# Order of the work at both ends of the first attention: roots between gathers, one pair alone in turn 0, the last outputs turned over before the second features

## What was changed

The setup gathers pair 0 alone. The first attention then gathers pairs 1, 2 and 3 in its head, each as two tiles, a reciprocal root, and six tiles, with the embedding of the next pair behind it. Turn 0 is taken out of the loops of VectorE and ScalarE: all four maxima and exponentials of pair 0 come before the statistics of pair 1. On TensorE the second pair's tokens come after the scores of the first. At the other end TensorE does the second features of pair 5 before the scores are applied for pair 7, then turns over the output of pair 7, and then does the second features of pair 6; ScalarE copies in that order.

```diff
@@ setup, GpSimd
-            for tile in range(4 * T):
+            for tile in range(2 * T):
                 nc.gpsimd.indirect_dma_start(
...
-            pool.wait_ge(gathered, 4 * T * 16)
+            pool.wait_ge(gathered, 2 * T * 16)
@@ attention0, GpSimd
             def gather(n, tiles):
-                if n >= 6:
+                if n >= 5:
                     pool.wait_ge(embedded, n - 3)
...
             def embed(n):
-                if n >= 2:
-                    pool.wait_ge(gathered[n % 4], (n + 2) // 4 * 16 * TILES)
+                if n:
+                    pool.wait_ge(gathered[n % 4], (n + 3) // 4 * 16 * TILES)
...
             embed(0)
-            embed(1)
-            reciprocal_root(0, var1, rstd1, 0)
-            reciprocal_root(0, var1, rstd1, 1)
-            gather(2, range(TILES))
-            embed(2)
-            gather(3, range(TILES))
+            for n in range(3):
+                gather(n + 1, range(2))
+                reciprocal_root(0, var1, rstd1, n)
+                gather(n + 1, range(2, TILES))
+                if n < 2:
+                    embed(n + 1)
             for n in range(PAIRS):
...
-                if n + 2 < PAIRS:
+                if n and n + 2 < PAIRS:
                     reciprocal_root(0, var1, rstd1, n + 2)
@@ attention0, VectorE
             stats1(0)
             norm1(0)
+            for k in range(T):
+                maxima(0, k)
             stats1(1)
-            maxima(0, 0)
-            maxima(0, 1)
-            for n in range(PAIRS):
+            norm1(1)
+            scale_values(0)
+            maxima(1, 0)
+            maxima(1, 1)
+            stats1(2)
+            for n in range(1, PAIRS):
...
-                if n:
-                    add_outputs(n - 1)
-                    stats2(n - 1)
+                add_outputs(n - 1)
+                stats2(n - 1)
@@ attention0, TensorE
             def tokens_first(n):
                 pe.wait_ge(oT_sb, n + 1)
-                if n == PAIRS - 1:
-                    pe.wait_ge(x2T_sb, 2 * n)
-                elif n >= 2:
+                if n >= 2:
                     pe.wait_ge(x2T_sb, 2 * n - 2)
...
             def second_features(n):
                 pe.wait_ge(x2_ready, n + 1)
-                if n == PAIRS - 2:
+                if n == PAIRS - 1:
                     pe.wait_ge(x2T_sb, 2 * n)
                 else:
-                    pe.wait_ge(h_added, min(n + 2, PAIRS))
+                    pe.wait_ge(h_added, n + 2)
...
             for n in range(PAIRS):
-                if n + 1 < PAIRS:
+                if n and n + 1 < PAIRS:
                     tokens(n + 1)
                 score(n, 2)
                 score(n, 3)
                 if n:
                     tokens_first(n - 1)
+                else:
+                    tokens(1)
+                if n == PAIRS - 1:
+                    second_features(n - 2)
...
                 apply(n)
-                if n >= 2:
+                if 2 <= n < PAIRS - 1:
                     second_features(n - 2)
                 if n + 1 < PAIRS:
                     project_values(n + 1)
+            tokens_first(PAIRS - 1)
             second_features(PAIRS - 2)
-            tokens_first(PAIRS - 1)
             second_features(PAIRS - 1)
@@ attention0, ScalarE
             copy_xT(0)
             copy_mixT(0)
-            for n in range(PAIRS):
+            for k in range(T):
+                weigh(0, k)
+            copy_xT(1)
+            copy_mixT(1)
+            for n in range(1, PAIRS):
                 weigh(n, 0)
...
-                if n:
-                    copy_oT(n - 1)
+                copy_oT(n - 1)
...
             copy_x2T(PAIRS - 3)
+            copy_oT(PAIRS - 1)
             copy_x2T(PAIRS - 2)
-            copy_oT(PAIRS - 1)
             copy_x2T(PAIRS - 1)
```

## What the kernel has to compute

```python
def reference(x, ...):
    h = _L0_tok_ref(x, L0_tok_W)                 # row of a table per token, zero where the id is 0
    h = h + _L0_attn_ref(_layernorm(h), Wq, Wk, Wv)
    h = h + _L0_ffn_ref(_layernorm(h), ...)      # experts, routed by the mean of each sequence
    h = h + _L1_attn_ref(_layernorm(h), ...)     # 8 heads, the 32 largest scores kept
    h = h + _L1_ffn_ref(_layernorm(h), ...)
    return h

def _L0_attn_ref(x, Wq, Wk, Wv):
    Q, K, V = x @ Wq.T, x @ Wk.T, x @ Wv.T
    scores = einsum('bqd,bkd->bqk', Q, K) / sqrt(D)
    attn = softmax(scores, axis=1)               # over the queries
    return einsum('bqk,bkd->bqd', attn, V)
```

## The kernel as it stood

| | |
|---|---|
| median of 3 executions | 2627.88 us (2627.0 to 2628.93) |
| the profiled execution | 2626.45 us |
| its span in the trace | 2624.7 us |
| busy over the span | PE 79%, VectorE (DVE) 90%, ScalarE (ACT) 67%, GpSimd (POOL) 70% |
| setup, up to the first operation of the first attention | 0 to 27.23 us |
| first attention, up to its last copy out of PSUM | 27.23 to 215.2 us |

### Profiler output for the unedited kernel

The page is one execution under the profiler, slowest core; times in us unless marked ns, Lnnn a source line. Parts: engine busy times, 40 slices in busy tenths (PEclk is TensorE's granted clock), DMA queues, the critical chain, the costliest instruction groups (busy, mean ns, idle before and its releaser), DMA issues. The chain is left out here.

```text
span 2624.7 us, 49110 instructions
## 1 busy us (share of the span) xinstructions
PE 2076.5 (79%) x11402; PEld 1223.0 (47%) x11402; DVE 2369.2 (90%) x8957; ACT 1753.2 (67%) x3285; POOL 1842.8 (70%) x2818
## 2 busy tenths in 40 slices
PE   3773748888888888888888888888888888888687
PEld 1221325555555555555555555555555555554444
DVE  3662969999999999999999999999999999999554
ACT  2342427777777777777777777777777777777455
POOL 6721437777777777777777777777777777777333
PEclk9886869999999999999999999999999999999899
DMA  1000100000000000000000000000000000000122
GB/s 36 16 1 12 21 8 10 10 10 10 10 10 10 10 10 10 10 10 11 10 10 10 10 10 10 10 10 10 10 10 12 10 10 10 10 10 8 45 67 50
DMA packets 58192, 36.59 MB, mean 14 GB/s; under 512 B 37832, under 2 KB 48588, under 8 KB 58157
## 3 DMA queue, kind: packets, MB, share of 16 engines
q1 hardware_dynamic: 55235, 33.53, 5.6%
q0 software_dynamic: 2048, 2.10, 0.4%
q10 hardware_dynamic: 874, 0.58, 0.1%
HBM read 13.91 MB, written 2.10 MB: 6 GB/s over the span
## 5 line engine op out<-in xcount | busy, mean ns | idle before, releaser
L1022 PE MATMUL c_ps_o<-c_expT,c_vals 128*33 128x128 f32 x5120 | 657.1, 276 | 324.8 <-ACT c_expT L1124 317.7
L1022 PEld LDWEIGHTS c_ps_o<-c_expT,c_vals 128*33 128x33 f32 x5120 | 519.9, 111 | 611.4 <-ACT c_expT L1124 585.9
L1200 POOL TENSOR_TENSOR c_masked<-c_scores,c_masked 128x516 f32<-128x516 f32 x512 | 655.6, 1280 | 3.0 <-ACT c_masked L1114 3.0
L1114 ACT ACTIVATE c_masked<-c_scores,c_shift 128x516 f32<-128x516 f32 x512 | 370.7, 724 | 427.2 <-POOL c_shift L1193 427.2
L1003 PE MATMUL c_ps_s<-c_kT,c_qT 128*128 128x512 f32 x1024 | 551.8, 621 | 10.0 <-ACT c_kT L1086 1.3
L1272 DVE MATCH_REPLACE8 c_left<-c_largest,c_left 128x274 f32<-128x274 f32 x1024 | 436.9, 427 | 0.0
L1274 DVE MAX8 c_largest<-c_left 128x8 f32<-128x274 f32 x1024 | 436.1, 426 | 0.0
L1187 POOL TENSOR_TENSOR c_lesser<-c_both,c_greater 128x258 int32<-128x258 int32 x512 | 375.5, 733 | 68.1 <-DVE c_greater L1235 2.4
L1119 ACT ACTIVATE c_masked<-c_masked,c_shift 128x516 f32<-128x516 f32 x512 | 370.8, 724 | 41.1 <-POOL c_masked L1200 41.0
L1193 POOL TENSOR_TENSOR c_shift<-c_largest,c_factors 128x2 f32<-128x2 f32 x512 | 151.9, 297 | 327.4 <-DVE c_largest L1276 327.4
L1124 ACT ACTIVATE c_expT<-c_ps_t 128x640 f32<-128x640 f32 x512 | 357.4, 698 | 3.1 <-PE c_ps_t L1012 3.1
(11 more groups left out here) (183 smaller groups left out, 2643.7 us busy)
## 6 DMA issues: line engine op xcount, KB each, us to landing
c_x_in<-normedT SPq DMA_DIRECT2D x128, 128.0 KB
d_w_routed<-in_w_routed SPq DMA_DIRECT2D x64, 129.0 KB, 2.0
c_w_qk<-w_qk SPq DMA_DIRECT2D x128, 16.2 KB
c_vals<-mem_v SPq DMA_DIRECT2D x128, 0.5 KB
out<-d_result SPq DMA_DIRECT2D x8, 256.0 KB, 2.6
c_w_vm<-w_vm SPq DMA_DIRECT2D x64, 18.3 KB
e_w<-in_w_b SPq DMA_DIRECT2D x32, 32.5 KB, 1.8
hidden<-in_table,token_ids POOLq DMA_INDIRECT x64
```

Source lines behind the costliest of these rows:

```text
L1022: last = nc.tensor.matmul(ps_o[0:HV, j * P:(j + 1) * P], vals[u][:, c, :], expT[j % 2][:, c, :], start=(c == 0), stop=(c == T))
L1114: nc.scalar.activation(masked[j % 2][:, :], scores[u][:, j, :], ACT.Relu, scale=-STEEP, bias=shift[:, j, 1:2]).then_inc(dropped, 1)
L1200: nc.gpsimd.tensor_tensor(masked[j % 2][:, :], scores[u][:, j, :], masked[j % 2][:, :], ALU.subtract) \
```

## Measured

About level: a run takes 0.13% less time than it did.

The changed kernel takes 2624.03 us (2622.05 to 2628.18, median of 20 executions); the kernel before takes 2627.74 us (2625.96 to 2629.47, 20 executions of the same series). The ratio is 0.9987, with a 95% interval of 0.9981 to 0.9993: about 3.7 us faster.

A forecast was written before the change was run, and what follows sets the result against it. The prediction took GpSimd to bound the kernel at the head; 1 us from the head and 5 from the closing chain made 6, and 2627.9 - 6 = 2621.9 us. It predicted 2621.8 us, between 2618 and 2625.5.

The forecast's parts named there:

- the earlier start is worth next to nothing: Attention's head: starting 10 us earlier removes no gather, so nearly all goes into a longer wait for pair 3's root.
- the four waits that it named: GpSimd, head: landing 1.55 us and second root about 3.5 us, against 0.9 and 3.7 us at the roots before.
- the strongest way to the other side: Head: pair 0's chain at slow clock holds GpSimd's second root 7 us more, giving 2628 us; same 0.41, slower 0.03.
- the closing chain moves up by 4.7 to 5.2 us: Attention's tail: copy, output, statistics, root and features come 4.7 us earlier, perhaps 5.2 with TensorE at its faster clock.
- the head gives 1 us: Second norm's root: VectorE follows it at about 92.6 instead of 93.59 us, 1 us saved and carried through later turns.
- the last one: Whole program: the attention's gain of 1 + 5 = 6 us is subtracted in full from 2627.9, giving 2621.9 us.

## Review

### Why the forecast of 6 us less held in direction and range, and 3.7 us came

**The main cause** of the 3.7 us is the order at the end of the attention. The program before made ScalarE copy two sets of second features before the last output, though that output had been ready for 4.7 us, and everything that remained (output, statistics, root, normalising, features) hung on it. With the new end alone, and the old start and head, the kernel took 3.9 us less (ratio 0.9985, 0.9976 to 0.9994); with the new start and head alone 0.9 us less, which its interval (0.9987 to 1.0005) does not tell from nothing.

**That the earlier start is worth next to nothing, right.** Setup hands over 10.2 us earlier because GpSimd issues eight gathers fewer there, but the same eight come back in the attention's head. GpSimd's list of work up to the embedding of pair 4 holds the same 40 gathers, and that embedding started at 77.33 us where it had started at 76.78; the forecast had said 0.7 us later, though the four waits that it named come to 0.45 (1.55 and 3.5, less 0.9 and 3.7). Pair 3's root, which VectorE needs to normalise that pair, stands behind it, so VectorE, 14 us ahead at pair 2, waited 12.02 us at pair 3. That GpSimd's order took the time was shown by reordering its loop, with no work taken away, so that pair 3's root stands ahead of ten gathers and an embedding instead of behind them: pair 3 was normalised at 73.60 us instead of 85.34, the attention ended at 199.01 us instead of 208.70, and the kernel took 2613.47 us, 15.1 below before. The later roots and the saving of tokens moved in the same run, so their shares are not told apart. What the forecast had named as the strongest way to the other side, that pair 0's own chain holds the second root by 7 us more, did not come: GpSimd waited 3.07 us there in one trace and 3.83 in another, where 3.5 were forecast.

The Trainium skill's page "GPSIMD Engine Reference", section Key points, calls GpSimd the only option for indirect DMAs. The traces agree as far as they go: all 64 gathers of either kernel were issued there. No run here tried another engine.

**That the closing chain moves up by 4.7 to 5.2 us, right.** The copy of the last output began 0.05 us behind its application instead of 4.73 us, and the turning over behind it took 0.66 us instead of 1.11, as the granted clock stood at 1.00 (2.4 GHz) there instead of 0.50: together 5.1 us. In a second trace of the unchanged kernel the copy waited 5.18 us, which would make it 5.6.

**That the head gives 1 us, only partly.** The forecast took it from 1.7 us by which the root was done before VectorE used it. The first use of the second norm's root came 1.1 us earlier in the first pair of traces, as forecast (92.47 us for 93.59). But in a second trace the unchanged kernel had it at 92.33 us, 0.03 us behind the root, and the changed one at 93.00. The forecast took a value of one execution as fixed. What can be said is that the last application ended 199.4 us in on average before and 198.8 after, a difference that is smaller than that between the two executions of the changed kernel (198.2 and 199.3).

**The step that failed is the last one, which carried the attention's gain to the end of the program unchanged.** Each kernel was traced in two executions. The attention ended 6.5 us earlier in the first pair of traces and 5.5 in the second, 6.0 on average, the forecast's very sum, though made up of 5.4 from the closing chain and 0.6 from the head where 5 and 1 were forecast. But from there to the end the program took 2412.1 us in both traces of the changed kernel, against 2409.5 and 2410.6 before: 2.0 us of 6.0 were given back, behind all changed code. Of these, 1.4 us are lost before the second attention starts, and two places account for them. The first is the barrier between the attention's last copy and the router's first operation, in the kernel before and then in the changed one:

```profile
215.02 0.19 ACT L542 ACTIVATION_READ_ACCUMULATOR normedT<-a_ps_o 64x1 f32 x1
218.39 0.07 DVE L626 MEMSET r_load_rows<- 16x16 f32 x1 [5.79 <-PEq L115]
```
```profile
208.51 0.19 ACT L550 ACTIVATION_READ_ACCUMULATOR normedT<-a_ps_o 64x1 f32 x1
212.54 0.07 DVE L637 MEMSET r_load_rows<- 16x16 f32 x1 [6.44 <-PEq L115]
```

It lasts 3.84 us instead of 3.18; all four traces with the new head show 3.83 or 3.84, and all three without it 3.18 or 3.19. The second is the experts' start: their first eight matmuls took 6.21 us in both traces, against 5.14 and 5.64. The granted clock (column PEclk, where 1.00 is 2.4 GHz) shows what differs, in stretches of 2 us from the first matmul, the kernel before first, its two traces one after the other (columns: stretch, its length, busy time and instructions of PE, PEld, DVE, ACT, POOL, then PEclk, DMA share, GB/s):

```profile
242.10:244.10 2.00, 1.93 (x3) 0.93 (x4) 0.64 (x3) 0.00 (x0) 0.00 (x0) 0.50 0.17 33
244.10:246.10 2.00, 2.00 (x5) 0.96 (x4) 0.00 (x0) 1.15 (x2) 0.00 (x0) 0.74 0.16 33
246.10:248.10 2.00, 2.00 (x5) 0.52 (x4) 0.00 (x0) 1.60 (x3) 0.00 (x0) 1.00 0.10 24
```
```profile
242.20:244.20 2.00, 1.93 (x3) 0.93 (x4) 0.64 (x3) 0.00 (x0) 0.00 (x0) 0.50 0.15 33
244.20:246.20 2.00, 2.00 (x4) 0.92 (x3) 0.00 (x0) 0.83 (x2) 0.00 (x0) 0.50 0.17 33
246.20:248.20 2.00, 2.00 (x5) 0.57 (x4) 0.00 (x0) 1.49 (x3) 0.00 (x0) 0.99 0.06 11
```

and then the first trace of the changed one:

```profile
236.20:238.20 2.00, 1.90 (x3) 0.91 (x4) 0.64 (x3) 0.00 (x0) 0.00 (x0) 0.50 0.15 33
238.20:240.20 2.00, 2.00 (x4) 0.95 (x3) 0.00 (x0) 0.80 (x2) 0.00 (x0) 0.50 0.16 32
240.20:242.20 2.00, 2.00 (x4) 0.53 (x2) 0.00 (x0) 1.08 (x2) 0.00 (x0) 0.70 0.08 16
242.20:244.20 2.00, 2.00 (x5) 0.60 (x5) 0.00 (x0) 0.86 (x2) 0.00 (x0) 1.00 0.16 27
```

After the same idle of 15.6 us TensorE starts at 1.2 GHz in both kernels. The rise to 2.4 GHz comes within the second stretch in the first trace of the kernel before, at the start of the third in its second trace, and well within the third in the changed kernel, so that the same eight matmuls last 1.1 and 0.6 us longer there. The Trainium skill's page "TensorE: Matmul & The Clock Gate", Part 1, gives 1.2 GHz as the default of the clock and 2.4 GHz as its busy state, and says that activity releases the lower one. The rows agree: 0.50 in the first stretch after the idle, and 1.00 at the end.

**What stays open.** Why the barrier is 0.65 us longer behind the new head was not tried. That the later rise of the clock follows from when the experts start fits all seven traces (two of each kernel, and one each of the new end alone, the new start and head alone, and the reordered GpSimd loop): all that end the attention before 210 us show 6.2 to 6.4 us, the others 5.1 to 5.6. But the same four are also the ones with the new order at the end, and no run moved the experts' start by itself, so which of the two it is was not shown. The other 0.6 us lie behind the start of the second attention, which alone took 2091.1 and 2089.7 us in the two traces of the changed kernel.

### What to carry to other kernels

Moving an issue from a prologue into the loop makes the prologue shorter, not the issuing engine's list: count what stands on that engine ahead of the first result that another engine waits for, and move that result ahead of the issues instead (here a reordered loop took 15.1 us less than the kernel before, where the change took 3.7). At the end of a phase, put the operation whose successors form the longest chain first in every engine's program. And do not take a phase's gain for the program's: what follows need not keep its length, as the barrier and the clock at the experts' start show here, with 2 of 6 us given back.

### What the runs showed that had not been expected

The same eight matmuls, behind 15.6 to 16.3 us of idle, took 5.14 to 6.39 us in seven traces; the later the granted clock rose from 1.2 to 2.4 GHz in them, the longer they took. And the first use of the second norm's root differed by 1.3 us between two executions of the same kernel (93.59 and 92.33 us), more than the 1 us that the head of this change was forecast to give.
